# Weight products of a batch taken in three parts between the picks of the next batch

## The diff under test

The product in parts of 10, 10 and 12 relations.

`product_of` takes a range of relations. `batch` calls it behind each of the first three pieces of picks, with relations 0 to 9, 10 to 19 and 20 to 31. The waits are only ahead of the first part, and the signal to VectorE only behind the last. The matmuls, their operands and the PSUM bank are the same; the accumulation now stays open across the sums and picks between, which write other banks. The product behind the very last batch is still one piece.

```diff
 RING = 10
+THIRDS = (0, 10, 20, R)
...
-                def product_of(b, z, n):
-                    pe.wait_ge(MSG.sums_kept, v * NG + b * BATCH + n + 2)
-                    pe.wait_ge(MSG.added, v * NG + b * BATCH + 1)
-                    for r in range(R):
+                def product_of(b, z, n, f=0, e=R):
+                    if f == 0:
+                        pe.wait_ge(MSG.sums_kept, v * NG + b * BATCH + n + 2)
+                        pe.wait_ge(MSG.added, v * NG + b * BATCH + 1)
+                    for r in range(f, e):
                         last = pe.matmul(ps[0:D, 4 + 3 * z, 0:n * W], relF[:, r * D:(r + 1) * D], sums[:, z, r, 0:n * W], start=(r == 0), stop=(r == R - 1))
-                    last.then_inc(MSG.product, 1)
+                    if e == R:
+                        last.then_inc(MSG.product, 1)
 
                 def batch(b, z, n, nth, behind):
                     for t in range(n):
                         sums_of(b, z, t, n, nth)
                         if t < len(PIECES):
                             pick(b, z, *PIECES[t])
-                        if t == 0 and behind is not None:
-                            product_of(behind, 1 - z, BATCH)
+                        if t < 3 and behind is not None:
+                            product_of(behind, 1 - z, BATCH, THIRDS[t], THIRDS[t + 1])
```

## The computation

```python
# stage 1 and 2: edge counts, then two propagation hops, a layer, a norm
h = x
for _ in range(K_HOPS):
    h = segment_sum(norm[:, None] * h[row], col, num_segments=n)
x = layernorm(x + relu(h @ W.T + b))
# stage 3: messages by relation
rel_weight = einsum('rb,bio->rio', coeff, basis)          # 32 matrices of 64 x 64
src_feats = x[source_idx]                                  # 103125 rows
for r in range(32):
    msg = src_feats @ rel_weight[r] * (edge_type == r)[:, None]
    out = out.at[target_idx].add(msg)
out = out / max(in_degree, 1)[:, None] + x @ self_weight + bias
x = layernorm(x + out)
```

## Where the time went without the edit

| | before |
|---|---|
| time, median of 3 runs | 1398.13 us (1387.17 to 1404.57) |
| the profiled execution | 1383.99 us, span 1382.2 us |
| granted TensorE clock, mean | 0.965 |
| busy TensorE matmuls | 1101.3 us (80%) |
| busy VectorE | 971.2 us (70%) |
| busy ScalarE | 895.0 us (65%) |
| busy GpSimd | 636.6 us (46%) |

### Its profile

One profiled execution on the slowest core, in us unless ns is written; L12 is line 12 of the kernel. 1 busy time (PEld: TensorE's weight loads), 2 busy tenths in 40 slices (PEclk: granted clock), 3 DMA queues, 4 the chain that ended last, 5 costly groups with the idle time before them and its releaser, 6 DMA issues.

```text
span 1382.2 us, 38596 instructions
## 1 busy us (share of the span) xinstructions
PE 1101.3 (80%) x11760; PEld 881.0 (64%) x11760; DVE 971.2 (70%) x3043; ACT 895.0 (65%) x1818; POOL 636.6 (46%) x599
## 2 busy tenths in 40 slices
PE   6455555555569663899998999999899999999994
PEld 5111111111159653798887898888798888888983
DVE  5899999999945677556765577567666675666564
ACT  6999999999901112656675566666666666657561
POOL 3000000000000001777787787777777777877760
PEclk9899999999969997899998999999999999999997
DMA  3000000000020001121112111111111112111111
GB/s 61 1 0 0 0 0 0 0 0 0 0 21 18 8 11 57 41 53 42 41 38 54 40 37 40 53 41 41 37 50 46 39 40 54 37 41 39 24 23 24
DMA packets 38283, 39.80 MB, mean 29 GB/s; under 512 B 24635, under 2 KB 24638, under 8 KB 38107
## 3 DMA queue, kind: packets, MB, share of 16 engines
q0 software_dynamic: 18432, 18.91, 6.4%
q1 hardware_dynamic: 16457, 18.91, 5.1%
q10 hardware_dynamic: 3282, 0.82, 0.3%
HBM read 36.32 MB, written 1.60 MB: 27 GB/s over the span
## 4 chain that ended last, share of the span: by engine, by line
PE 28%; POOL 26%; issue 19%; ACT 13%; DVE 7%; DMA 3%; ACTq 3%; POOLq 1%; DVEq 0%; SPq 0%
POOL adj L394 26%; PE ps L821 9%; ACT u L448 7%; PE ps L829 7%; PE ps L807 5%; ACT away L448 4%; PE ps L761 3%; DMA adj<-x_rows,idx 2%; ACTq L448 1%; ACTq L446 1%; PE ps L738 1%; ACT u L454 1%; PE ps L665 1%; DMA xs<-in_x 1%; DVE u L1120 1%
## 5 line engine op out<-in xcount | busy, mean ns | idle before, releaser
L394 POOL DMA_INDIRECT adj<-x_rows,idx x576 | 622.1, 1080 | 322.6 <-issue 170.3
L1146 DVE TENSOR_SCALAR adj<-adj,u 125x1024 f16<-125x1024 f16 x580 | 251.1, 487 | 239.1 <-PE ps L821 228.8
L821 PE MATMUL ps<-u,adj 125*128 125x128 f16 x5800 | 352.4, 222 | 0.2
L821 PEld LDWEIGHTS ps<-u,adj 125*128 125x128 f16 x5800 | 339.3, 99 | 19.3 <-issue 13.5
L694 PE MATMUL ps<-u 128*128 128x450 f16 x808 | 189.1, 356 | 154.5 <-ACT u L454 152.3
L556 ACT COPY adj<-ps 128x576 f32<-128x576 f32 x202 | 130.0, 643 | 229.6 <-PE ps L807 229.3
L1136 DVE TENSOR_SCALAR adj<-u,key 128x576 f16<-128x576 f16 x808 | 254.7, 382 | 20.5 <-PE ps L807 15.2
L807 PE MATMUL ps<-adj 128*128 128x288 f16 x1616 | 227.7, 289 | 45.3 <-DMA adj<-x_rows,idx 36.7
L694 PEld LDWEIGHTS ps<-u 128*128 128x128 f16 x808 | 65.9, 97 | 277.5 <-issue 220.1
L929 DVE TENSOR_SCALAR u<-iota_k,u 128x450 f16<-128x450 f16 x808 | 216.4, 332 | 1.2 <-issue 1.2
L807 PEld LDWEIGHTS ps<-adj 128*128 128x128 f16 x1616 | 148.4, 98 | 99.0 <-DMA adj<-x_rows,idx 26.4
(11 more groups left out here) (156 smaller groups left out, 517.1 us busy)
## 6 DMA issues: line engine op xcount, KB each, us to landing
adj<-in_src SPq DMA_DIRECT2D x29, 448.0 KB
adj<-x_rows,idx POOLq DMA_INDIRECT x576, 2.4
adj<-in_src SPq DMA_DIRECT2D x29, 52.0 KB
xs<-in_x ACTq DMA_DIRECT2D x1, 700.0 KB
x_rows<-u SPq DMA_DIRECT2D x25, 28.0 KB
u<-u SPq DMA_DIRECT2D x1, 512.0 KB, 4.2
u<-in_L_gnn_basis SPq DMA_DIRECT2D x2, 240.0 KB, 8.7
x_rows<-u SPq DMA_DIRECT2D x25, 3.2 KB
```

What stands on the lines that cost most here:

```text
L394: pool.indirect_dma_start(got16[:, s, j, :], None, x1_rows, bass.IndirectOffsetOnAxis(ap=idx[:, s, j:j + 1], axis=0)).then_inc(MSG.got[s], 16)
L821: last = pe.matmul(ps[:, 5 + c // J, c % J * P:(c % J + 1) * P], masks[0:LO, (z * HI + h) % RING, c * P:(c + 1) * P], split1[0:LO, h, :], ...
L1146: dve.tensor_scalar(masks[0:LO, (z * HI + h) % RING, :], picks16[0:LO, z, :], nodes_at[0:LO, h:h + 1], None, ALU.is_equal).then_inc(MSG.dv ...
```

## Expected

The prediction took GpSimd's gathers to bound the last stage, TensorE close behind. From 1398 us it took 3 us for fewer small TensorE waits and added 1 us for possible stalls: 1396 us, 8 times in 10 between 1385 and 1405.

## Timing with the edit

The edit cost 1.4% of the run time.

| | before | with the change |
|---|---|---|
| time, median of 10 runs | 1395.87 us (1386.98 to 1404.57) | 1414.0 us (1406.17 to 1420.87) |
| ratio to before, 95% interval | | 1.0138 (1.0099 to 1.0177) |
| span of the profiled execution | 1382.2 us | 1412.2 us |
| granted TensorE clock, mean | 0.965 | 0.959 |
| busy TensorE matmuls | 1101.3 us | 1135.0 us |

The kernel got slower by 18 us, or 1.4%. The two profiled executions are 30 us apart, as the one of the kernel before, 1383.99 us, was faster than each of its ten runs; differences read from the two traces are that much larger than those of the times.

What follows compares the result with a forecast made beforehand.

Steps and rivals of the forecast that it cites:

- The gathers set the pace: Last stage: GpSimd's gathers have no gap, 20 of a batch take about 27 us; TensorE is close behind.
- VectorE and ScalarE have slack in any case: Last stage: both engines have room to spare, so buffers released sooner are worth nothing to an engine not waiting.
- the fifth block and the next batch stand where they stood: Last stage: the change leaves the fourth and fifth block and the next batch unmoved; only second and third blocks' sums start earlier.
- late one-hots would give back 3 us: TensorE's small waits for late one-hots and masks: perhaps 0.1 us a batch gained, 3 us in all.
- how the change fills those: VectorE's waits for used masks, 133.6 us in 500, the longest 8.3 us, would be filled better.
- The price of the parts: Product on TensorE: the forecast has no term for splitting it, saying only that no matmul or gather is removed.
- the sum: Whole kernel: 1398 - 3 + 1, so 1396 us.
- The rival named: Second and third blocks' sums: late gathers stall TensorE about 1.3 us in each of 28 batches, 1434 us; over 2% slower 0.04.

## Looking back

### Why the prediction was wrong

The prediction was no difference (1396 us, 1385 to 1405 us); measured was 1414.0 us beside 1395.87 us, ratio 1.0138 (1.0099 to 1.0177).

**The cause.** The last part of the product (the matmuls with the 32 relation matrices) ends so late that VectorE, which works in its own order, stands in front of the instructions that add the product to the output and waits for it: 113.5 us in the last stage, up to 4.3 us a batch, none of it before. Behind these adds stand the one-hots (the matrices of zeros and ones that TensorE's sums take) of the next four blocks. They come late, and TensorE's wait for them grows from 3.9 to 22.4 us. Behind most of the longer stalls its clock falls to 1.2 GHz, 10 times in the stage against 3 before. With the three parts kept and only the adds moved behind the one-hots the kernel took 1376.44 us, 38 us less than with the change. With the product in two halves, which ends before VectorE comes to the adds, it took 1390.76 us, beside 1386.27 us of the kernel before in the same stretch of runs. With the whole product, not split, put behind the third piece of picks (the matmuls that pick rows out of the resident features) it took 1419.36 us. With the product whole and early, and only the adds moved to where VectorE's loop goes round, the one-hots were late as well, and it took 1413.3 us. So the time goes with the late one-hots, and splitting alone does not bring it.

**The gathers set the pace: held before, not after.** The prediction said that GpSimd has no gap and the rows come just in time. In the kernel before that is so: rows are 1.4 to 3.6 us old when TensorE uses them, in 28 of 29 batches. It still had no gap after the change, and its last gather ended 9.5 us later (1351.9 us, 1342.4 us before). But the end of the span came 60.3 us behind that last gather, 39.8 us before. So about 20 of the 30 us between the two traces are TensorE falling behind the gathers. A saturated engine sets the pace only as long as the one close behind it stays there. By estimate TensorE had no more than the 1.5 us a batch between its mean batch and its shortest one (27.63 and 26.12 us).

**"VectorE and ScalarE have slack in any case": the step that failed.** With it failed that the fifth block and the next batch stand where they stood, and that late one-hots would give back 3 us: the sums of blocks 5 to 7 and the next first block took 5.61 us in place of 5.20. VectorE is busy for two thirds of the stage, and that was taken for slack. The slack was in its waits for used masks. The prediction weighed only how the change fills those (they fell from 221.3 to 128.8 us, as expected) and left out that the change moves what another of its instructions waits for. The signal of the product comes 7.8 us later in the batch (18.7 us behind the start of the first piece of picks, 10.9 us before). That was to be read from the timeline: the adds stood 6.1 us behind the end of the whole product, and the two pieces of picks (2.85 us each) and two blocks' sums (1.15 us each) that the change puts ahead of that end are more than that.

**The price of the parts was taken as nothing.** Two more places where TensorE goes from the picks (fp16) to the product (fp32) and back cost 0.5 us a batch: 7.36 us for the three parts in place of 7.06 us, and 2.78 us in place of 2.68 us for each of the two pieces of picks that now stand right ahead of a part. That is 13 us of TensorE's time over 27 batches. Whether the types or the shapes make it was not tried. With the change TensorE is the slower engine, so this is a part of the 1.17 us that a batch got longer. It is not what decides: with the adds moved the kernel pays the same price and its median is the lowest, 1376.44 us.

**The clock was not in the sum.** The first piece of picks takes 4.44 us on average, 4.08 us before, which is 0.36 us x 27 = 10 us. In the rows the 56 matmuls take 4.93 us at a granted clock of 0.55, and 3.3 us at full clock, and each fall stands behind a gap of 1.4 us or more. One matmul of these takes 107 ns from start to start in the slow stretch and 56 ns outside it. The Trainium skill, TensorE: Matmul & The Clock Gate, Part 1, says that the clock gate has just two levels and depends on how busy the engine has been; the trace agrees, and so it does with that section's 106.7 and 55.6 ns for matmuls of 128 columns.

**The rival named was not the one that came.** It had TensorE stall on late rows, as its sums stand right behind their gathers. That wait fell from 24.5 to 2.8 us in the last stage. Its size for the stall, 1.3 us a batch, was near the 1.17 us measured, for another reason.

**In-order queues.** The Trainium skill, PSUM — Partial Sum Buffer, Engine vs sequencer instructions, says that the queues of ScalarE, VectorE and GpSimd are strict first-in, first-out. The change shows what an order kept so costs: one-hots whose inputs were long there waited behind adds whose input was not.

### What to carry to other kernels

When a change moves work within one engine, look up who waits for the signal at its end, and where in its own order that engine stands then; if the signal now comes later than the waiter, all that is queued behind the waiter is late too. If a product is split, its consumer may have to move along: the same split took 1414 us with the adds in their old place and 1376 us with them three blocks further on. The consumer's move is no gain by itself: in the kernel with the whole product it took 1413 us, beside 1397 us without it. Where two engines are both near full, compare batch by batch how long before its use the data is ready; that tells which sets the pace, and how little the other may lose.

### What the runs showed of the hardware

- Of 12 stalls of TensorE of 1.7 us or more in the last stage with the change 9 were followed by a fall to 1.2 GHz, and 3 of 7 in the kernel before. Behind most of the falls the 56 matmuls of picks took 1.6 us longer (4.93 and 3.30 us), so that a stall of 1.7 us with a fall behind it cost about twice its own length. What decides whether a fall comes was not tried.
- The gap of VectorE at the turn of its loop was 1.3 to 1.8 us with one-hots ahead of it and 3.1 to 3.5 us with the adds ahead of it, which read their place from a register. Why it differs was not tried.
- A gather instruction takes 0.94 us, but 13 to 24 of the 576 took 1.6 to 6.7 us: 64 us in all before, 75 us with the change, and 36 us in the kernel with three parts and the adds moved. Nothing in the traces tied them to the change, and their cause is open. They hold up a kernel that is paced by its gathers, as the one before is, and a part of the 20 us by which the kernel with the adds moved beats it may be theirs. Single runs of the kernel before took 1365.74 and 1359.4 us, less than any run of that kernel.
